# A selective-scan and expert kernel on one core: another order of GpSimd's work, a written-out chunk loop, and separate index columns

**Profiler page.** The page is one execution under the profiler, slowest core; times in us unless marked ns, Lnnn a source line. Parts: engine busy times, 40 slices in busy tenths (PEclk is TensorE's granted clock), DMA queues, the critical chain, the costliest instruction groups (busy, mean ns, idle before and its releaser), DMA issues. The chain is left out here.

```text
span 1690.1 us, 23615 instructions
## 1 busy us (share of the span) xinstructions
PE 1437.7 (85%) x6746; PEld 960.1 (57%) x6747; DVE 1291.1 (76%) x1446; ACT 883.5 (52%) x1985; POOL 1126.6 (67%) x656
## 2 busy tenths in 40 slices
PE   6877897989789788968978897898772999999997
PEld 4444454546445444534544454454342899999996
DVE  4499999999999999999999999999966222222222
ACT  3565766766676676677666667766620111111111
POOL 2486887988787798879778887977931333433333
PEclk9897998989899898989989898998885999999999
DMA  3414223131422314041223404133105766777772
GB/s 97 169 39 140 76 79 129 63 149 38 149 76 90 110 71 161 13 172 64 97 75 111 153 18 157 48 113 123 45 17 185 247 201 203 220 213 206 216 213 56
DMA packets 68578, 202.91 MB, mean 120 GB/s; under 512 B 17846, under 2 KB 31436, under 8 KB 68492
## 3 DMA queue, kind: packets, MB, share of 16 engines
q1 hardware_dynamic: 54426, 184.89, 31.3%
q0 software_dynamic: 13488, 16.13, 5.3%
q10 hardware_dynamic: 578, 0.99, 0.2%
HBM read 189.95 MB, written 12.03 MB: 120 GB/s over the span
## 5 line engine op out<-in xcount | busy, mean ns | idle before, releaser
L728 POOL TENSOR_TENSOR ring<-dtu,brep 128x1536 f32<-128x1536 f32 x191 | 662.2, 3472 | 153.8 <-DVE states L750 99.8
L770 PE MATMUL py<-ring,ident 128*128 128x384 f32 x1536 | 593.5, 535 | 132.8 <-ACT yg L783 83.6
L750 DVE TENSOR_TENSOR_SCAN states<-states,ring 128x768 f32<-128x768 f32 x320 | 560.5, 1751 | 4.7 <-POOL ring L728 3.2
L770 PEld LDWEIGHTS py<-ring,ident 128*128 128x128 f32 x1536 | 307.8, 207 | 383.3 <-issue 103.5
L713 ACT ACTIVATE states<-dt_,aneg 128x376 f32<-128x376 f32 x768 | 406.6, 561 | 0.1
L752 DVE TENSOR_TENSOR ring<-states,crep 128x768 f32<-128x768 f32 x320 | 306.3, 957 | 11.0
L710 ACT ACTIVATE states<-zero_cols 128x16 f32<-128x16 f32 x384 | 70.3, 183 | 324.2 <-DVE ring L752 300.5
L1593 ACT ACTIVATE act_g<-gate 128x768 f32<-128x768 f32 x55 | 44.6, 811 | 306.4 <-PE up L1587 306.4
L1550 POOL DMA_INDIRECT xs<-x_scratch,yidx x56 | 55.4, 990 | 221.3 <-DVE yweight L1622 192.0
L1616 DVE COPY yidx<-place 128x1 int32 (+1 forms) x56 | 8.5, 154 | 250.8 <-DMA out_tokens<-ys,yidx 250.7
L530 PE MATMUL pf<-xT,wxz 97*128 97x384 f32 (+1 forms) x384 | 145.8, 518 | 20.3 <-ACT zs L545 19.4
(11 more groups left out here) (250 smaller groups left out, 1897.1 us busy)
## 6 DMA issues: line engine op xcount, KB each, us to landing
brep<-b_c_rows SPq DMA_DIRECT2D x64, 768.0 KB, 4.1
crep<-b_c_rows SPq DMA_DIRECT2D x64, 768.0 KB, 5.8
w<-in_w SPq DMA_DIRECT2D x55, 768.0 KB, 4.4
rest<-in_w_rest SPq DMA_DIRECT2D x55, 384.0 KB, 4.9
wd<-in_wd SPq DMA_DIRECT2D x8, 576.0 KB, 6.4
ptok<-in_p_tok SPq DMA_DIRECT2D x8, 384.0 KB, 6.8
pT<-in_p_T SPq DMA_DIRECT2D x7, 384.0 KB, 7.4
out_tokens<-h SPq DMA_DIRECT2D x8, 288.0 KB, 2.2
```

The lines of the kernel that those rows point to most:

```text
L728: gp.tensor_tensor(ring[:, w % NRING], dtu[:, d, o, :].unsqueeze(1).to_broadcast([128, GN, T]), brep[:, ng], ALU.mult).then_inc(dbu_ok, 1)
L750: v.tensor_tensor_scan(h_in, h_in, x_in, 0.0, ALU.mult, ALU.add).then_inc(scan_ok, 1)
L770: mm = pe.matmul(py[:, 0:T], ident[:], ring[:, w % NRING, i, :], start=(ng == 0 and i == 0), stop=False)
```

**Timings so far.**

| what | before |
|---|---|
| time, median of 3 runs (range) | 1696.59 us (1695.55 to 1696.84) |
| the profiled execution: its own time, its span | 1691.85 us, 1690.1 us |
| PE, DVE, ACT, POOL busy in the span | 1437.7, 1291.1, 883.5, 1126.6 us |
| start, 0 to 40 us: DVE, ACT busy | 19.07, 13.66 us |
| chunks, 250 to 1210 us: PE, DVE, ACT, POOL busy | 826.40, 923.52, 655.11, 789.01 us |
| routing, 1250 to 1300 us: PE, DVE busy | 12.68, 36.07 us |
| first tiles, 1300 to 1350 us: PE busy | 44.37 us |
| tiles, 1350 to 1650 us: PE, DVE busy, granted PE clock | 293.97, 77.94 us, 1.00 |

**Reference program.**

```python
dt = softplus(dtx @ dt_w.T + dt_b)
dA = exp(dt[..., None] * A)                          # 384 channels, 16 states
dBu = dt[..., None] * Bm[:, :, None, :] * u[..., None]
def step(h, inp):                                    # along the 48 tokens
    dA_t, dBu_t, C_t = inp
    h = dA_t * h + dBu_t
    y = einsum('bdn,bn->bd', h, C_t)
    return (h, y)
...
h = h + mamba_forward_and_backward(layernorm(h))
logits = layernorm(h) @ router_w.T
top_w = softmax(top_k(logits, 2))
for e in range(8):
    out += (silu(x @ Wg[e].T) * (x @ Wu[e].T)) @ Wd[e].T * w_e[:, None]
```

**Modification.** Seven units of a chunk, not eight, give GpSimd the product with C, and they are others; two small pieces of work move to other slots. The chunk loop becomes a Python loop, so that its four passes are written out. At the start ScalarE does three of the eight copies of folded weights after the first layer norm, not before it. In the expert stage the gather has index columns of its own (gidx), and the scatter's column is written later, just before the tile's rows are weighted. The three steps that make the owner of each tile move up in the routing chain, TensorE no longer waits for them at the first tile, and the weights of tiles 1 to 3 are asked for right after them.

```diff
-POOL_C = (0, 4, 13, 15, 16, 17, 19, 23)
+POOL_C = (4, 8, 10, 13, 15, 16, 23)
...
+        FIRST = 5
         def act_rest(act):
             act.wait_ge(w_in, LOADED)
             act.activation(aneg[:], aneg[:], ACT.Exp).then_inc(set_act, 1)
-            act_fold_in(act, range(len(GROUPS)))
+            act_fold_in(act, range(FIRST))
+
+        def act_folds_left(act):
+            act_fold_in(act, range(FIRST, len(GROUPS)))
...
-        FETCH = {10: ["load"], 14: ["pstat"], 18: ["angle"], 20: ["bias"], 23: ["turn"]}
+        FETCH = {10: ["load"], 14: ["pstat"], 18: ["angle"], 22: ["bias"], 23: ["turn"]}
-        BACK = {... 6: ["rs"], 7: ["shift"], 8: ["h2_norm"], 11: ["h2"],
+        BACK = {... 6: ["rs"], 8: ["shift"], 9: ["h2_norm"], 11: ["h2"],
...
-            for step in ("embed", "embed_rs", "x1", "negate", "xT", "xT_out"):
+            for step in ("embed", "embed_rs", "x1", "folds_left", "negate", "xT", "xT_out"):
...
-            with eng.Fori(2, NCH - 2) as c:
+            for c in range(2, NCH - 2):
                 run(eng, steps, plan(c, False, False, True))
...
+        gidx = sb("gidx", [128, 4], I32)
...
-            gp.indirect_dma_start(xs[:, b, :], None, dram["x3"], bass.IndirectOffsetOnAxis(ap=yidx[:, r:r + 1], axis=0)).then_inc(xs_in[b], 16)
+            gp.indirect_dma_start(xs[:, b, :], None, dram["x3"], bass.IndirectOffsetOnAxis(ap=gidx[:, r:r + 1], axis=0)).then_inc(xs_in[b], 16)
...
-        def dve_y(v, j, b, n):
+        def dve_y(v, j, b, n, r):
+            v.tensor_copy(yidx[:, r:r + 1], place[:, bass.ds(j, 1)]).then_inc(yx_ok, 1)
+            wait(v, y_out[b], 16 * n)
             v.wait_ge(y_ps, j + 1)
-            wait(v, y_out[b], 16 * n)
             v.wait_ge(wt_ok, j + 1)
...
-        def dve_idx(v, j, b, n, r):
-            wait(v, y_out[b], 16 * (n - 1))
-            v.tensor_copy(yidx[:, r:r + 1], place[:, bass.ds(j, 1)]).then_inc(ix_ok, 1)
+        def dve_idx(v, j, r):
+            v.tensor_copy(gidx[:, r:r + 1], place[:, bass.ds(j, 1)]).then_inc(ix_ok, 1)
...
             gp.wait_ge(y_sb, j + 1)
             alone(gp)
+            gp.wait_ge(yx_ok, j + 1)
...
             turn(v, v.tensor_tensor_scan(ends[:], one8[:], tiles_f[:], 0.0, ALU.mult, ALU.add), "ends")
+            turn(v, v.tensor_tensor(le[:], tile_f..., ends..., ALU.is_ge), "ge")
+            turn(v, v.tensor_reduce(owner_f[:], le[0:1], AX.X, ALU.add), "sum")
+            turn(v, v.tensor_scalar(owner[:], owner_f[:], float(E - 1), None, ALU.min), "owner")
...
                 turn(v, v.tensor_tensor(is_row[:, k], ..., ALU.is_equal), f"row{k}")
-            turn(... "ge")
-            turn(... "sum")
-            turn(... "owner")
             v.wait_ge(rt_t, 1)
...
+            sp.wait_ge(rv.sem, rv.after("owner", 0))
+            for j in range(1, NW):
+                sp_tile(sp, j, j)
             for e in range(3, HEAD):
                 down_weights(e)
-            sp.wait_ge(rv.sem, rv.after("owner", 0))
-            sp_tile(sp, 1, 1)
             for b in range(2):
                 sp.wait_ge(xs_in[b], 16)
-            for j in range(2, NW):
-                sp_tile(sp, j, j)
...
-            pe.wait_ge(rv.sem, rv.after("owner", 0))
             pe_xT(pe, 0, 0, 1)
```

More of the change, by code:

```diff
@@ L1153, in build_mamba @@
                9: ["steps", "z01_out", "z2"], 10: ["z2_out"]}
-        BACK = {2: ["out01"], 3: ["out01_add"], 4: ["out2"], 5: ["out2_add"], 6: ["rs"], 7: ["shift"], 8: ["h2_norm"], 11: ["h2"],
+        BACK = {2: ["out01"], 3: ["out01_add"], 4: ["out2"], 5: ["out2_add"], 6: ["rs"], 8: ["shift"], 9: ["h2_norm"], 11: ["h2"],
                 14: ["stat3"], 15: ["rs3", "shift3"], 17: ["x3"], 18: ["x3T0"], 19: ["x3T0_out"], 20: ["x3T1"], 21: ["x3T1_out"],
@@ L1339, in _ @@
                 "rest": lambda e, c, k: act_rest(e),
+                "folds_left": lambda e, c, k: act_folds_left(e),
                 "fold_out": lambda e, c, k: act_w2t(e),
@@ L1519, in build_experts @@
         y_sb = sem("rows_ready")
-        ix_ok = sem("row_places_ready")
+        ix_ok = sem("gather_places_ready")
+        yx_ok = sem("scatter_places_ready")
         own_ok = sem("own_weights_picked")
@@ L1627, in pool_y @@
             alone(gp)
+            gp.wait_ge(yx_ok, j + 1)
+            if not isinstance(j, int):
+                alone(gp)
             wait(gp, y_out[1 - b], 16 * (n + b))
@@ L1639, in build_experts @@
         rv = Steps(sem("routing_dve"), "max0 eq0 cand0 best0 pick0 left max1 eq1 cand1 best1 pick1 both diff "
-                   "den w0 w1 totals cum tiles0 tiles1 tiles2 ends starts excl off map s slots slot in_tile at_row in_tile_f at_row_f "
-                   "tile0 id0 row0 tile1 id1 row1 ge sum owner empty above token place began of_tile")
+                   "den w0 w1 totals cum tiles0 tiles1 tiles2 ends ge sum owner starts excl off map s slots slot in_tile at_row in_tile_f at_row_f "
+                   "tile0 id0 row0 tile1 id1 row1 empty above token place began of_tile")
         MIDDLE = float(NTOK // 2)
@@ L1700, in dve_route @@
             turn(v, v.tensor_tensor_scan(ends[:], one8[:], tiles_f[:], 0.0, ALU.mult, ALU.add), "ends")
+            turn(v, v.tensor_tensor(le[:], tile_f[:].unsqueeze(2).to_broadcast([128, NJ, E]), ends[:].unsqueeze(1).to_broadcast([128, NJ, E]), ALU.is_ge), "ge")
+            turn(v, v.tensor_reduce(owner_f[:], le[0:1], AX.X, ALU.add), "sum")
+            turn(v, v.tensor_scalar(owner[:], owner_f[:], float(E - 1), None, ALU.min), "owner")
             turn(v, v.tensor_tensor(starts[:], ends[:], tiles_f[:], ALU.subtract), "starts")
@@ L1717, in dve_route @@
                 turn(v, v.tensor_tensor(is_row[:, k], col[:].unsqueeze(1).to_broadcast([128, NTT, 128]), at_row_f[:, k].unsqueeze(2).to_broadcast([128, NTT, 128]), ALU.is_equal), f"row{k}")
-            turn(v, v.tensor_tensor(le[:], tile_f[:].unsqueeze(2).to_broadcast([128, NJ, E]), ends[:].unsqueeze(1).to_broadcast([128, NJ, E]), ALU.is_ge), "ge")
-            turn(v, v.tensor_reduce(owner_f[:], le[0:1], AX.X, ALU.add), "sum")
-            turn(v, v.tensor_scalar(owner[:], owner_f[:], float(E - 1), None, ALU.min), "owner")
             v.wait_ge(rt_t, 1)
@@ L1727, in dve_route @@
             turn(v, v.scalar_tensor_tensor(place[:, 0:NJ], token[:], MIDDLE, empty[:], ALU.add, ALU.add), "place")
-            dve_idx(v, 0, 0, 0, 0)
-            dve_idx(v, 1, 1, 0, 1)
+            dve_idx(v, 0, 0)
+            dve_idx(v, 1, 1)
             turn(v, v.tensor_tensor(begun[:], tile_f[:].unsqueeze(2).to_broadcast([128, NJ, E]), starts[:].unsqueeze(1).to_broadcast([128, NJ, E]), ALU.is_ge), "began")
@@ L1826, in _, with turned @@
             dve_route(v)
-            def turned(j, b, n):
+            def turned(j, b, n, r):
                 dve_weight(v, j, b, n)
@@ L1831, in turned @@
                 if not isinstance(j, int) or j > 0:
-                    dve_y(v, j - 1, 1 - b, n - 1 + b)
+                    dve_y(v, j - 1, 1 - b, n - 1 + b, (r - 1) % 4)
             def tile(j, b, n, r):
-                dve_idx(v, j + 2, b, n + 1, (r + 2) % 4)
-                turned(j, b, n)
+                dve_idx(v, j + 2, (r + 2) % 4)
+                turned(j, b, n, r)
             def last(j, b, n, r):
-                turned(j, b, n)
-                dve_y(v, j, b, n)
+                turned(j, b, n, r)
+                dve_y(v, j, b, n, r)
             all_tiles(v, tile, last)
```

**Estimate beforehand.** It took VectorE to bound the kernel up to 1246 us and TensorE after 1300 us. Chunk stage -4, start -2, routing +1.4 and expert loop -5 summed to -9.6 us, so 1687 us, 1679 to 1696 in 8 of 10 cases.

**Effect.** Run time went down by 1.7%.

The kernel after takes 1667.32 us (median of 4 runs, 1665.55 to 1667.39), the kernel before 1696.07 us (4 runs, 1693.92 to 1696.84): ratio 0.983, 95% interval 0.9813 to 0.9847. It is 28.8 us faster, three times the forecast 9.6 us.

What follows compares the result with a forecast made beforehand.

Steps and rivals of the forecast that it cites:

- Chunk stage: Stage up to 1246 us: more products on VectorE, no back edges and fewer waits for ScalarE's decays, together about -4 us.
- eight more products: Chunk stage: one product fewer on GpSimd is one more on VectorE in each of eight chunks, +7.7 us.
- the loop's back edges: Chunk stage: three back edges left VectorE 7.3 us without work; written out, they should vanish, -7.3 us.
- the third: Chunk stage: with GpSimd's consecutive units broken up, VectorE waits less for ScalarE's decays, -4 us of 7.4 us.
- Expert loop: Expert stage: a tile's gather no longer waits for a scatter to release the shared index column, -5 us.
- Start: Before the first layer norm: three folds leave ScalarE's way; left folds come back before the transposed copy, so -2 us.
- routing: Between chunks and experts: three owner steps, formerly under TensorE's counting, now stand in the serial chain, +1.4 us.
- the earlier weights: First expert tiles: asking for weights earlier saves little, since the first tiles did not wait for them.

**Why the prediction was wrong.**

It forecast 1687 us, a gain of 9.6 us; measured were 1667.32 us, a gain of 28.8 us. The direction was right, and each of the four stages moved the way it was forecast to; the chunk stage did so for another reason in part, and the sizes were too small. **The main cause of the outcome is double: gathers in the expert stage no longer wait for scatters (about 12 us: with the index columns alone the tiles took 354.0 instead of 366.0 us and the kernel 1685.0 instead of 1695.0 us), and the chunk stage is 12.1 us shorter, half by GpSimd's order (-6.2 us alone) and half by the written-out loop (-6.3 us alone).** As kernel times these three parts alone gained 10.0, 5.9 and 4.3 us, 20.2 in sum; the other 8.6 us, the shorter start among them, were not tried alone.

- *Chunk stage, forecast -4 us, measured -12.1 us.* Two of the three terms held: eight more products cost 7.4 us (7.7 forecast), and the loop's back edges, 7.3 us, vanished. The step that failed is the third, that breaking up the run of units 15, 16 and 17, in which GpSimd takes the product, would save VectorE 4 us of waiting for ScalarE's decays. These waits rose from 8.6 to 18.6 us, with GpSimd's order alone to 15.1 us and with the loop alone written out to 13.0 us. That a VectorE that is held up less asks for its decays sooner fits this, but was not tested by itself.
- *The term that was missing, put at nothing.* VectorE's instructions with two inputs in SBUF, in the small work between the units, were long because GpSimd was multiplying: max(x,0)+y, the first of the step-size instructions, took up to 4.48 us where 1.35 us is its own time. With GpSimd's order alone this group and that of the angles became 9.6 and 8.1 us shorter, which pays for the products (7.4 us) and for the longer ScalarE waits (6.5 us). The forecast compared idle times; this loss stands in the busy time, so VectorE at 923.5 of 960 us looked full of work.
- *How it was shown.* A tensor_tensor in the place of max(x,0)+y was held as long (4.46 us); a scalar_tensor_tensor with one input in PSUM was not (0.957 us beside GpSimd's work); a GpSimd that waited for the first of the three step-size instructions moved the stretch to the third (4.47 us), and one that waited for all three removed it. That last kernel won only 2.3 us: at the loop's three back edges VectorE stood still 8.7 us longer than before, for a reason that stays open. So the cause of the stretch is shown, but what its removal by a wait is worth is not.
- *Expert loop, forecast -5 us, measured -11.4 us from first to last tile.* The mechanism was right, the size was off: the term was read from 300 us of TensorE's wait list (5.1 us). Distances between tiles lost 12.8 us against 6.54 us each: 4.5 us up to the eighth tile, about half of it ahead of that window, and 8.4 us behind it, of which idle time shows about half. Many later tiles took 6.6 to 6.9 us with little or no idle time listed, where the ends of matmuls are modelled. The 366.0 us of the 54 distances would have given 13 us.
- *Start, forecast -2 us, measured -3.75 us; routing, forecast +1.4 us, measured +3.0 us.* The start's term, for three copies of folded weights that ScalarE makes behind the first layer norm, was too small: that layer norm starts 2.1 us earlier, and the path behind it is shorter too. Even 3.75 us is at the low end: in six other kernels with the old start the first scan came at 66.4 to 68.8 us, here at 62.5 us. The routing lost the 1.49 us of the three steps that make the owner of each tile, as forecast, and another 1.7 us where VectorE waits for TensorE's sum over the last unit (6.8 to 8.5 us), a wait that also stood at 8.5 us with GpSimd's order alone. The start and these steps were read from the traces and not tried by themselves.
- *First tiles.* The forecast that the earlier weights save little held for the distances of the first tiles; the time from the first gather to the first gate matmul fell by 1.7 us, and stayed at 6.3 us with the index columns alone.

**What to carry to other kernels.**

Look for the same instruction with two durations before looking at idle time: an engine that is 96% busy can be waiting inside its instructions, and a line whose mean is well above its shortest instance says so. When GpSimd and VectorE share the work, lay GpSimd's long multiplications beside VectorE instructions that have an input in PSUM, and keep them away from those with two SBUF tensors. For a loop of equal tiles, take the loss from the distance between tiles, not from the list of waits. Where a list names a releaser at a loop's back edge, look at the branch and the instruction behind it before blaming that engine.

**What the runs showed of the hardware.**

- VectorE instructions with two tensors in SBUF and GpSimd's tensor_tensor exclude each other for a whole instruction, in both directions: 1.35 us became 4.46 us, and 3.45 us became 4.47 us. The profile books it as the waiting side's duration, with 0.0 us idle. With one input in PSUM nothing was seen in 16 of 16 cases (0.957 or 0.958 us). The Trainium skill, page "SBUF — State Buffer", section "SBUF: two separate sides", describes this: an exclusive lock on a port pair that the two engines share, also for a VectorE instruction with two SBUF inputs. These traces agree: 4.46 us against 1.35 us of its own.
- A back edge of the chunk loop left VectorE without work for 2.4 us, 7.3 us in all for the three, and such waits were gone once the loop was written out. From the branch to the next instruction of the sequencer it was 2.7 to 2.9 us on VectorE, 0.2 to 0.3 us on GpSimd and SyncE; in the kernel where GpSimd waited for all three step-size instructions it was 5.5 to 5.7 us on VectorE, and why is open. The Trainium skill, page "Runtime: NRT & Kernel Launch", section "Instruction fetch mechanics", says that a taken branch out of the fetched window has to fetch first; whether that is the 2.4 us, no run here shows.
